# Two chained cross-attention layers: late weights staged elsewhere, loads and key rows as list steps, output rows in two parts

## The chip, the cores and the metric

The kernel runs as one program on the 8 cores of a Trainium2 chip. Each core works on 4 of the 32 batch elements and repeats everything that depends on the weights alone; no core talks to another. The time is device microseconds of the slowest core, the median of several runs.

Five engines have queues of their own and meet only at semaphores: TensorE (PE: matmuls and transposes), VectorE (DVE), ScalarE (ACT), GpSimd (POOL) and SyncE (SP, which here only issues DMAs). An engine works through its queue in order, so an instruction that waits holds up all that stands behind it. ACT and POOL issue DMAs too.

## The reference

Per batch element x is 112 x 320, the context 375 x 512 for the kernel (77 text tokens and 298 image tokens), and there are 20 heads of 16 channels. Layer 0 feeds layer 1:

```python
# layer 0
q, k, v       = x @ Wq, text @ Wk, text @ Wv
k_ip, v_ip    = ip @ Wk_ip, ip @ Wv_ip
text_out      = softmax(q_h @ k_h.T * scale) @ v_h
text_probs    = softmax(q @ k.T * scale)                 # over all channels, no heads
sem           = (text_probs @ text) @ ip.T * scale
ip_out        = (softmax(q_h @ k_ip_h.T * scale + 0.5 * sem) * spatial_mask) @ v_ip_h
x             = (text_out + ip_out) @ Wout + bout + x
# layer 1: keys of the other tokens, 8 image tokens under a mask made from boxes
x             = (sdpa(q, k, v) + sdpa(q, k_ip, v_ip, mask)) @ w_out + b_out + x
```

## The kernel before

**The order.** One table of text, `ORDER`, names every step as `batch.step.layer.index`. `all_periods` walks it once per engine, and each engine issues its own part of a step (`step_of_pe`, `step_of_dve`, `step_of_act`, `step_of_pool`, `step_of_sp`). So the table fixes the order of every queue, and moving a name moves it on each queue that has a part in it. Batches overlap: while layer 1 of batch b computes its exponentials, the projections of batch b+1 stand between them.

**One batch.** `ctx` splits the context into a high and a low part (products are three matmuls: hi x hi, hi x lo, lo x hi). `kt` and `k.0.m` give layer 0's keys, `q` the queries, `v` the values (`begin.v...` is the first half of one), `tp`, `gram`, `tpT`, `sem`, `semT` the semantic term. `qs` and `ks` copy queries and keys by DMA into the stacked tiles `q_st` and `k_st` (L385; SP or POOL issues them). `max.lay.h` computes the scores of one head (L1128) and DVE takes the row maxima (L801, L805, L806). `mT` transposes 24 or 16 rows of maxima; ACT copies them into `max_rows`, and two DMAs (L408, both from SP) put them into rows of `q_st`, so that the following `exp` matmuls (L1144) subtract them. `exp` writes scores; in layer 0 DVE adds the semantic term (L818) and ACT exponentiates (L608), in layer 1 ACT alone (L614). `pv` multiplies with the values (L1167), ACT copies to `att`. `oT.0` to `oT.2` transpose the outputs (L1024), DVE normalises them (L830 to L843) and adds the two parts (L849), `hsT` transposes the result, ACT copies it to `rowT` (L554), `out` multiplies with `wo` (six matmul records at L1014), DVE adds the residual (L862). In layer 0 `xT` and `q.1` follow, in layer 1 `store`.

**The first batch.** Its weights come from HBM while it starts: eight matrices, two halves each, `load.0` to `load.15` (320 KB a half; L436). A half lands in one of seven stages, four in the buffer `prob`, three in the buffer `wo`. `weight.w` then makes the high part on ACT (L537) and the low part on DVE (L723, w below 5) or POOL (L958). A load into a stage that was used waits until the low part of the last user is made. Matrices in the order of loading: k_text0, k_ip0, k_text1, v_ip0, v_text0, v_text1, k_ip1, v_ip1. `prob` is also where the exponentials go, so the first `exp` on DVE waits for the low part of all eight. `wo` gets its own weights (L497) after that.

The loads 0 to 11, the constants, x and `wq[0]` (the query weights, 576 KB) are issued at the head of SP's queue, ahead of the table; `load.12` to `load.15` stand in the table. Four small rows of constants for the keys (`aux`) are loaded and stacked at the head of POOL's queue.

Of the kernel before, what the change touches and what calls it, by code (L numbers as in the profile page):

```python
# [55 lines left out]
0.max.0.7 0.max.0.16 0.ks.0.3 0.k.1.0 0.mT.0.0 0.weight.6 0.max.0.17 0.begin.k.1.1 0.max.0.18 0.max.0.19 0.max.0.12 0.k.1.1
0.max.0.13 0.weight.7 0.begin.v.1.0 1.next 0.max.0.14 0.max.0.15 0.v.1.0 0.begin.v.1.1 0.mT.0.1 0.ip.1 0.masks.0 0.v.1.1
0.v.1.2 0.ipk.1 0.mask.1 0.residual.0 0.exp.0.0.0 0.exp.0.0.1 0.exp.0.0.2 0.exp.0.1.0 0.ks.1.0 0.exp.0.1.1 0.exp.0.1.2
0.ks.1.1 0.exp.0.2.0 0.pv.0.0 0.exp.0.2.1 0.exp.0.2.2 0.pv.0.1 0.exp.0.3.0 0.exp.0.3.1 0.ipkT.1 0.wo.0 0.exp.0.3.2 0.pv.0.2
0.exp.0.4.0 0.exp.0.4.1 0.exp.0.4.2 0.ks.1.2 1.ctx.0.0 0.pv.0.3 1.ctx.0.1 0.ks.1.3 0.pv.0.4 0.oT.0.0 0.wq.1 0.extra 0.oT.0.1  # L60
0.oT.0.2 0.kip 1.ctx.0.2 0.masked 1.kt.0 0.ipv.1 0.hsT.0 1.qs.0.0 0.qs.1.0 0.qs.1.1 1.v.0.0 0.out.0 1.q.0 0.xT.1 1.k.0.0
0.q.1 1.k.0.1 1.k.0.2 0.qs.1.2 1.v.0.1 0.max.1.0 0.max.1.8 1.tp.0 1.begin.v.0.2 0.max.1.2 0.max.1.10 1.tpn.0 1.v.0.2
0.qs.1.3 0.max.1.4 1.gram.0 1.ks.0.0 0.max.1.6 0.max.1.16 1.qs.0.1 1.ks.0.1 1.begin.v.0.3 0.max.1.18 1.qs.0.2 1.v.0.3
0.max.1.12 1.tpT.0 0.mT.1.0 0.max.1.14 1.sem.0 1.begin.k.1.0 0.mT.1.1 1.max.0.0 1.max.0.1 1.k.1.0 1.max.0.8 1.begin.k.1.1
# [1309 lines left out]
```

## Time and profile before

| | us |
|---|---|
| median of 3 runs | 303.39 (302.38 to 303.43) |
| the profiled execution | 300.99 |
| its span on the slowest core (core 5) | 299.2 |
| spans of the eight cores | 296.4 to 299.2 |

The span runs from the first to the last instruction of a core. PE is busy in 277.3 us of it (93%), DVE in 185.8, ACT in 137.7, POOL in 60.5. Matmuls are pipelined, so a busy PE is not a PE at its peak.

### The profile page before, as it was taken

The page shows a single profiled execution, that of the slowest core. Times are in us where ns is not written, and L with a number is a line of the kernel's source. Part 1 is how long each engine was busy: PE and PEld are TensorE (multiplying, and loading weights), DVE is VectorE, ACT ScalarE, POOL GpSimd, SP SyncE. Part 2 cuts the span into 40 slices and gives each one's busy share as a digit, 9 for nine tenths or more (in the row PEclk, how much of TensorE's full clock was granted, in tenths as well). Part 3 has the DMA queues.
Part 4 walks back from the last instruction along what each step waited for, and adds up shares of the span by engine and source line. Part 5 has one row for each costly group of instructions (what it writes and reads, how often), then busy time and mean ns, then how long its engine had stood idle before and what let it go on. Part 6 is the DMA issues. An engine that isn't in the chain of part 4 may idle for free.

```text
span 299.2 us, 7264 instructions; the slowest of 8 cores (296.4 to 299.2 us)
## 1 busy us (share of the span) xinstructions
PE 277.3 (93%) x2842; PEld 243.4 (81%) x2842; DVE 185.8 (62%) x573; ACT 137.7 (46%) x311; POOL 60.5 (20%) x109
## 2 busy tenths in 40 slices
PE   5595899989799999999999999999999998899997
PEld 3495689769689988988999988898987887696875
DVE  3845277775047877866349787654398986217733
ACT  2454416584231267674322486644311267344760
POOL 1815166100027300000165000000391001040000
PEclk9799979999999999999999999999999999999999
DMA  6996952108847510562175221513573102570001
GB/s 167 302 288 143 234 137 87 64 21 202 191 94 184 131 26 16 129 196 71 41 190 140 70 84 29 135 37 87 123 178 80 29 2 53 107 174 4 5 4 38
DMA packets 22052, 32.10 MB, mean 107 GB/s; under 512 B 5596, under 2 KB 17338, under 8 KB 22011
## 3 DMA queue, kind: packets, MB, share of 16 engines
q1 hardware_dynamic: 17442, 22.66, 29.8%
q0 software_dynamic: 3552, 7.83, 11.4%
q10 hardware_dynamic: 1024, 1.15, 1.3%
q8 instruction: 23, 0.38, 0.5%
q14 instruction: 11, 0.09, 0.1%
HBM read 11.93 MB, written 0.57 MB: 42 GB/s over the span
## 4 chain that ended last, share of the span: by engine, by line
PE 67%; DVE 11%; DMA 11%; ACT 4%; SPq 4%; issue 2%; POOL 0%; DVEq 0%; POOLq 0%
PE ring_banks L1014 36%; PE outputs_pair L1167 9%; PE ring_banks L1128 7%; PE ring_banks L1144 7%; PE ring_banks L1024 4%; DMA prob<-in_w_v_text_dram 4%; DVE row_max L801 3%; SPq L385 3%; DMA wq<-in_Wq_dram 3%; ACT prob L608 2%; DMA ctx_in<-in_ctxT_dram 2%; DMA xT_in<-in_xT_dram 2%; DVE prob L818 2%; PE ring_banks L1275 2%; PE outputs_pair L1128 1%
## 5 line engine op out<-in xcount | busy, mean ns | idle before, releaser
L1014 PE MATMUL ring_banks<-w_hi,ctx_hi 128*125 128x320 f32 (+1 forms) x128 | 42.1, 329 | 6.1 <-issue 5.4
L1144 PE MATMUL ring_banks<-q_st,k_st 103*125 103x224 f32 x240 | 42.3, 291 | 1.1 <-DVE k_lo L771 0.3
L1128 PE MATMUL ring_banks<-k_st,q_st 96*112 96x376 f32 (+1 forms) x130 | 38.8, 361 | 1.9 <-DVE row_max L806 0.9
L1014 PE MATMUL ring_banks<-w_lo,ctx_hi 128*125 128x320 f32 (+1 forms) x128 | 40.1, 313 | 0.0
L1014 PE MATMUL ring_banks<-w_hi,ctx_lo 128*125 128x320 f32 (+1 forms) x128 | 40.0, 312 | 0.0
L818 DVE TENSOR_TENSOR prob<-ring_banks,semT 125x448 f32<-125x448 f32 x60 | 34.2, 617 | 8.9 <-PE ring_banks L1144 7.5
L1167 PE MATMUL outputs_pair<-prob,val 125*17 125x112 f32 x1280 | 37.4, 260 | 2.2 <-ACT prob L608 1.9
L1144 PEld LDWEIGHTS ring_banks<-q_st,k_st 103*125 103x125 f32 x240 | 33.3, 188 | 6.6 <-issue 3.5
L608 ACT ACTIVATE prob<-prob 125x448 f32<-125x448 f32 x60 | 32.7, 577 | 11.3 <-DVE prob L818 11.2
L806 DVE CUSTOM_DVE_ANT_0 ring_banks<-ring_banks,sem_f 112x298 f32<-112x298 f32 x80 | 37.2, 465 | 0.0
L1167 PEld LDWEIGHTS outputs_pair<-prob,val 125*17 125x17 f32 x1280 | 28.5, 97 | 8.3 <-ACT prob L608 3.9
L385 POOL DMA_DIRECT2D q_st<-q_hi x16 | 8.8, 555 | 125.8 <-ACT q_hi L528 124.9
L614 ACT ACTIVATE prob<-ring_banks 125x448 f32<-125x448 f32 x60 | 29.5, 545 | 5.9 <-PE ring_banks L1144 5.5
L1014 PEld LDWEIGHTS ring_banks<-w_hi,ctx_hi 128*125 128x125 f32 (+1 forms) x128 | 23.7, 185 | 8.3 <-issue 6.4
L801 DVE TENSOR_REDUCE row_max<-ring_banks 112x2 f32<-112x734 f32 x25 | 22.9, 916 | 10.6 <-PE ring_banks L1128 10.4
L1014 PE MATMUL ring_banks<-ctx_hi,w_hi 128*128 128x298 f32 (+2 forms) x80 | 27.2, 339 | 0.0
L1128 PEld LDWEIGHTS ring_banks<-k_st,q_st 96*112 96x112 f32 (+1 forms) x130 | 21.0, 179 | 7.4 <-DVE row_max L806 2.6
L1014 PE MATMUL ring_banks<-ctx_hi,w_lo 128*128 128x298 f32 (+2 forms) x80 | 25.9, 324 | 0.0
L1014 PE MATMUL ring_banks<-ctx_lo,w_hi 128*128 128x298 f32 (+2 forms) x80 | 25.9, 323 | 0.0
L805 DVE TENSOR_REDUCE row_max<-ring_banks 112x1 f32<-112x77 f32 x80 | 18.6, 232 | 9.2 <-PE ring_banks L1128 8.9
L1014 PEld LDWEIGHTS ring_banks<-w_lo,ctx_hi 128*125 128x125 f32 (+1 forms) x128 | 23.7, 185 | 0.1
L1014 PEld LDWEIGHTS ring_banks<-w_hi,ctx_lo 128*125 128x125 f32 (+1 forms) x128 | 23.5, 184 | 0.1
(145 smaller groups left out, 477.3 us busy)
## 6 DMA issues: line engine op xcount, KB each, us to landing
ctx_in<-in_ctxT_dram SPq DMA_DIRECT2D x4, 752.0 KB, 5.3
k_st<-k_hi POOLq DMA_DIRECT2D x16, 141.0 KB, 3.1
k_st<-k_hi SPq DMA_DIRECT2D x16, 141.0 KB, 2.6
...
```

Of the source, the lines that this page charges most:

```text
L385: queue.dma_start(words(st)[32 * third:32 * third + 32, j:PAIRS:QUADS, :], part[32 * quad:32 * quad + 32, 0:n, :])\
L608: nc.scalar.activation(dst, dst, ACT.Exp).then_inc(prob_done, 1)
L614: nc.scalar.activation(dst, bank(b, "exp", 1, g, c)[0:CT, 0:GROUP_W], ACT.Exp).then_inc(free(b, "exp", 1, g, c), 1)
L801: nc.vector.tensor_reduce(row_max[:, text:text + 2], t[0:S, :, IP1:T], AX_X, ALU.max)
L805: nc.vector.tensor_reduce(row_max[:, text:text + 1], t[0:S, IP0:T], AX_X, ALU.max)
L806: nc.vector.tensor_tensor_reduce(t[0:S, 0:IP0], t[0:S, 0:IP0], sem_f[:, 0:IP0], 1.0, LEAST, ALU.add, ALU.max, row_max[:, image:image + 1]) ...
L818: nc.vector.tensor_tensor(prob[0:CT, n % 2, c * GROUP_W:(c + 1) * GROUP_W].rearrange("p (h s) -> p h s", h=4), bank(b, "exp", 0, g, c)[0:C ...
L1014: last = nc.tensor.matmul(dst, *terms[t], start=(t == 0), stop=(t == n - 1))
L1024: last = nc.tensor.transpose(dst, src, identf[0:n, 0:n])
L1128: last = nc.tensor.matmul(t[0:S, 0:TP], q_st[place][0:rows, p, r * S:r * S + S], k_st[place][0:rows, p, :], start=True, stop=True)
L1144: last = nc.tensor.matmul(t[0:CT, r * PAIR_W:r * PAIR_W + PAIR_W], k_st[place][0:K_EXP, p, c * CT:c * CT + CT], q_st[place][0:K_EXP, p, :] ...
L1167: last = nc.tensor.matmul(pv[n % 2][32 * j:32 * j + PV_W, a * S:a * S + S], val[0:CT, place_of(b, lay), u, h * PV_W:h * PV_W + PV_W], prob ...
```

## The change

- **Stages.** `load.12` to `load.15` use only the three stages in `wo` (`stage_of`); `ip_in` moves from `prob` to the unused end of `att`. The first `exp` on DVE then waits for six matrices instead of eight.
- **Free steps.** Constants, x, `wq[0]` and `load.0` to `load.11` are steps of the table now; so are the two DMAs that stack the key rows (`aux.0`, `aux.1` on POOL).
- **Output rows in two parts.** `oT.1` is followed at once by the addition of the first 256 columns, `hsT` is two steps (two chunks, then one), each with its own ACT copy, and `out` has a first part (`begin.out`) of two chunks and a second of one.
- **Maxima.** `MAX_ROWS_BY = ("ACT", "SP")`: of the two DMAs of each `mT` ACT issues the first.
- **The table** is new from end to end.

```diff
-MAX_ROWS_BY = ("SP", "SP")
+MAX_ROWS_BY = ("ACT", "SP")
...
-0.ctx.0.0 0.ctx.0.1 0.qs.0.0 0.weight.0 0.ctx.0.2 0.warm.0 0.ks.0.0 0.weight.1 0.kt.0 0.weight.2 0.k.0.0 0.k.0.1 0.weight.3
+0.consts 0.ks.0.0 0.ctx.0.0 0.ctx.0.1 0.aux.0 0.weight.0 0.ctx.0.2 0.load.0 0.warm.0 0.weight.1 0.load.1 0.ks.0.1 0.ks.0.2
...
+        MIDDLE = 2 * 6
+
+        def stage_of(n):
+
+            return n % STAGES if n < MIDDLE else 4 + (n - MIDDLE + 1) % 3
...
+        def chunks_of(step):
+
+            return ((0, KC - 1), (KC - 1, KC))[step[2]] if step[0] == "hsT" else (0, KC)
...
             def load_weight(n):
                 if n >= STAGES:
 
-                    sp.wait_ge(weight_lo_done, n - STAGES + 1)
+                    user = [m for m in range(n) if stage_of(m) == stage_of(n)][-1]
+                    if user < 2 * LATE:
+                        sp.wait_ge(weight_lo_done, user + 1)
+                    else:
+                        sp.wait_ge(late_lo_done, user - 2 * LATE + 1)
...
             load(0)
-            for n in range(0, 4):
-                load_weight(n)
-            sp.dma_start(consts[:, :], c_const).then_inc(const_loaded, 16)
-            for n in range(4, 6):
-                load_weight(n)
-            load_x(0)
-            sp.dma_start(wq[:, 0], Wq[0]).then_inc(wq_loaded[0], 16)
-            for n in range(6, len(LOADS) - 4):
-                load_weight(n)
...
             def rows_transposed(b, *step):
+                first, end = chunks_of(step)
                 act.wait_ge(*filled(b, *step))
-                copy(rowT[:, :, :], bank(b, *step)[:, 0:KC * S].rearrange("p (k s) -> p k s", k=KC)).then_inc(free(b, *step), 1)
+                copy(rowT[:, first:end, :], bank(b, *step)[:, first * S:end * S].rearrange("p (k s) -> p k s", k=end - first))\
+                    .then_inc(free(b, *step), 1)
...
-                if n == 2:
+                if n > 0:
 
                     dve.wait_ge(*freed(b, *step))
-                    for part, dst in zip(hs2, (hs[:, 0:MOST * DH], hs[:, MOST * DH:C])):
-                        last = nc.vector.tensor_tensor(dst, dst, part, ALU.add)
-                    last.then_inc(hs_done, 1)
+                    dst = (hs[:, 0:MOST * DH], hs[:, MOST * DH:C])[n - 1]
+                    nc.vector.tensor_tensor(dst, dst, hs2[n - 1], ALU.add).then_inc(hs_done, 1)
...
-                        dve.wait_ge(*split_done(len(WEIGHTS) - 1))
-                        dve.wait_ge(ip_lo_done, 1)
+                        dve.wait_ge(weight_lo_done, 2 * LATE)
+                        dve.wait_ge(*split_done(MIDDLE // 2 - 1))
...
+            def output(b, lay, half):
+                evacuated(b, "hsT", lay, half)
+                if half == 0:
+                    if b == 0:
+                        pe.wait_ge(wo_loaded[lay], 16)
+                    claim(b, "out", lay)
+                t = bank(b, "out", lay)
+                for k in range(*chunks_of(("hsT", lay, half))):
+                    last = nc.tensor.matmul(t[0:S, 0:C], rowT[:, k, :], wo[:, lay, k, :], start=(k == 0), stop=(k == KC - 1))
+                if half == 1:
+                    last.then_inc(full(b, "out", lay), 1)
```

SP's queue from its start, before. `wq` is the query weights, the other names are the stages and the weight matrices:

```order
L426 DMA ctx_in<-in_ctxT_dram 128x1504
L436 DMA prob<-in_w_k_text0_dram 128x640 x2
L436 DMA prob<-in_w_k_ip0_dram 128x640 x2
L442 DMA consts<-in_const_dram 128x135
L436 DMA wo<-in_w_k_text1_dram 128x640 x2
L429 DMA xT_in<-in_xT_dram 128x336
L446 DMA wq<-in_Wq_dram 128x1152
L436 DMA wo<-in_w_v_ip0_dram 128x640
L436 DMA prob<-in_w_v_ip0_dram 128x640
L436 DMA prob<-in_w_v_text0_dram 128x640 x2
```

The same queue, as the change has it:

```order
L441 DMA ctx_in<-in_ctxT_dram 128x1504
L511 DMA consts<-in_const_dram 128x135
L455 DMA prob<-in_w_k_text0_dram 128x640 x2
L444 DMA xT_in<-in_xT_dram 128x336
L455 DMA prob<-in_w_k_ip0_dram 128x640 x2
L455 DMA wo<-in_w_k_text1_dram 128x640
L455 DMA prob<-in_w_v_text0_dram 128x640
L455 DMA wo<-in_w_k_text1_dram 128x640
L455 DMA prob<-in_w_v_ip0_dram 128x640
L455 DMA wo<-in_w_v_ip0_dram 128x640
L455 DMA prob<-in_w_v_text0_dram 128x640
L455 DMA wo<-in_w_k_ip1_dram 128x640
L509 DMA wq<-in_Wq_dram 128x1152
```

The second half of v_text0 (`load.9`) moved between the halves of k_text1 (`load.4`, `load.5`), and `wq[0]` moved from behind `load.5` to behind `load.12`.

ACT's queue around the first exponentials (L608) of batch 0, before. `w_hi<-prob` is `weight.7`, the last matrix:

```order
L537 CAST w_hi<-prob 128x2x320 x2
L528 ACTIVATE val<-ring_banks,consts 125x20x16
L528 ACTIVATE max_rows<-ring_banks 16x112
L702 CAST q_st1<-prob 128x128
L579 COPY val<-ring_banks 125x20x16 x2
L677 COPY ip_v<-ring_banks 32x320
L686 COPY mask_rows<-ring_banks 20x112
L635 DMA x_mid<-in_x_dram 112x320
L608 ACTIVATE prob<-prob 125x448 x7
```

The same place, as the change has it (L624 is the exponential, `w_hi<-wo` is `weight.7`):

```order
L595 COPY val<-ring_banks 125x20x16
L624 ACTIVATE prob<-prob 125x448 x2
L551 CAST w_hi<-wo 128x2x320 x2
L595 COPY val<-ring_banks 125x20x16
L624 ACTIVATE prob<-prob 125x448
L693 COPY ip_v<-ring_banks 32x320
L542 ACTIVATE max_rows<-ring_banks 16x112
L419 DMA q_st0<-max_rows 1x8x112
L624 ACTIVATE prob<-prob 125x448 x3
```

The first two exponentials now stand ahead of `weight.7` and the third behind it; the value copies of `v.1.2` and the copy of `ipk.1` moved between the exponentials, and an ACT DMA follows each copy to `max_rows`.

## Rows read from the trace of the kernel before

**Rows 1.** Who waited for whom, PE, core 5: us in total, times, longest.

```profile
PE ring_banks L1014 <- issue: 7.0, 3, 3.0
...
PE outputs_pair L1167 <- ACT prob L608: 1.9, 2, 1.1
...
PE ring_banks L1024 <- DVE hs L849: 0.7, 1, 0.7
...
PE ring_banks L1014 <- DMA wq<-in_Wq_dram: 0.5, 1, 0.5
```

**Rows 2.** The same view on core 7.

```profile
PE ring_banks L1014 <- issue: 2.7, 3, 2.0
PE ring_banks L1128 <- DMA q_st<-q_lo: 2.6, 1, 2.6
...
PE ring_banks L1014 <- DMA xT_in<-in_xT_dram: 0.9, 1, 0.9
```

**Rows 3.** Timeline, PE, batch 0's first products: start us, us, line, tiles, [idle before <- releaser].

```profile
18.01 0.42 PE L1014 MATMUL ring_banks<-ctx_hi,w_hi 128*128 128x376 f32 x1
...
20.22 2.20 PE L1014 MATMUL ring_banks<-xT_in,wq 128*128 128x112 f32 x18
...
23.07 0.41 PE L1014 MATMUL ring_banks<-w_hi,ctx_hi 128*125 128x320 f32 x1 [0.65 <-DVE w_lo L723]
...
24.94 0.30 PE L1014 MATMUL ring_banks<-ctx_hi 128*78 128x298 f32 x1
...
29.14 0.38 PE L1014 MATMUL ring_banks<-w_hi,ctx_hi 128*125 128x320 f32 x1 [2.39 <-issue]
```

**Rows 4.** Timeline, SP's DMA issues.

```profile
6.52 0.78 SPq L446 DMA_DIRECT2D wq<-in_Wq_dram  x1
...
69.28 1.13 SPq L497 DMA_DIRECT2D wo<-in_Wo_dram  x2
```

**Rows 5.** Timeline, DVE: low parts of k_ip0 and of the queries, first maximum.

```profile
11.98 1.55 DVE L723 TENSOR_TENSOR w_lo<-prob,w_hi 128x640 fp32r<-128x640 f32 x2
...
28.54 0.50 DVE L785 SCALAR_TENSOR_TENSOR q_all_lo<-ring_banks,q_all_hi 128x336 fp32r<-128x336 f32 x1
...
36.32 0.24 DVE L805 TENSOR_REDUCE row_max<-ring_banks 112x1 f32<-112x77 f32 x1 [3.13 <-PE ring_banks L1128]
```

**Rows 6.** Line L446, the load of wq[0].

```profile
DMA to landing us min/median/max: 12.3/12.3/12.3
```

**Rows 7.** DMA issues: tiles, queue, count, KB each, median us from issue to landing.

```profile
ctx_in<-in_ctxT_dram SPq DMA_DIRECT2D x4, 752.0 KB, 5.3
...
wo<-in_w_k_ip_dram SPq DMA_DIRECT2D x2, 320.0 KB, 4.5
```

**Rows 8.** Busy time by stretch: PE, PEld, DVE, ACT, POOL, granted clock, DMA share, GB/s.

```profile
11.00:12.00 1.00, 0.52 (x2) 0.54 (x3) 1.00 (x3) 0.74 (x2) 1.00 (x1) 0.50 1.03 274
27.00:29.00 2.00, 0.00 (x0) 0.00 (x0) 1.53 (x4) 1.09 (x4) 0.36 (x2) 1.00 0.85 204
39.00:40.00 1.00, 1.00 (x4) 1.00 (x4) 1.00 (x7) 0.00 (x0) 1.00 (x1) 0.50 0.80 131
```

**Rows 9.** Timeline, PE and ACT, exponentials and output of batch 0, layer 0.

```profile
56.18 0.46 PE L1144 MATMUL ring_banks<-q_st,k_st 103*125 103x224 f32 x2
...
57.43 3.26 ACT L608 ACTIVATE prob<-prob 125x448 f32<-125x448 f32 x6 [0.53 <-DVE prob L818]
...
67.37 0.96 PE L1167 MATMUL outputs_pair<-prob,val 125*17 125x112 f32 x32 [1.13 <-ACT prob L608]
...
76.77 1.57 PE L1014 MATMUL ring_banks<-wo,rowT 128*112 128x320 f32 x5 [1.61 <-issue]
```

**Rows 10.** Line L408, the DMAs of the row maxima: ns min/median/max.

```profile
L408 SPq DMA_DIRECT2D q_st<-max_rows x32: 636/734/891, 46.2 to 282.5; - x32
```

**Rows 11.** Timeline, the end.

```profile
293.89 0.44 ACT L554 COPY rowT<-ring_banks 128x336 f32<-128x336 f32 x1 [4.33 <-PE ring_banks L1024]
...
294.38 1.87 PE L1014 MATMUL ring_banks<-wo,rowT 128*112 128x320 f32 x6 [0.53 <-ACT rowT L554]
```

More of the change, by code:

```diff
@@ L56 @@
[L56 to L64, printed above, removed]
-1.max.0.9 1.k.1.1 1.max.0.2 0.exp.1.0.0 0.exp.1.0.1 1.max.0.3 0.exp.1.0.2 0.exp.1.1.0 1.max.0.10 1.ks.0.2 0.exp.1.1.1
@@ new lines @@
+0.kt.0 0.x 0.weight.2 0.k.0.0 0.k.0.1 0.weight.3 0.load.2 0.k.0.2 0.weight.4 0.q.0 0.aux.1 0.load.3 0.v.0.0 0.gram.0
+0.load.4 0.ks.0.3 0.load.9 0.tp.0 0.v.0.1 0.load.5 0.begin.v.0.2 0.tpn.0 0.tpT.0 0.v.0.2 0.sem.0 0.max.0.0 0.load.7
+0.max.0.1 0.load.6 0.max.0.8 0.load.8 0.semT.0 0.weight.5 0.begin.k.1.0 0.max.0.9 0.max.0.2 0.max.0.3 0.load.12
+0.begin.v.0.3 0.max.0.10 0.wq.0 0.max.0.11 0.qs.0.0 0.ones.0 0.qs.0.1 0.v.0.3 0.max.0.4 0.qs.0.2 0.load.10 0.max.0.5 0.k.1.0
+0.begin.k.1.1 0.residual.0 0.max.0.6 0.load.11 0.max.0.7 0.max.0.16 0.qs.0.3 0.weight.6 0.k.1.1 0.begin.v.1.0 0.max.0.17
@@ new lines @@
+0.qs.1.1 1.q.0 0.begin.out.0 0.out.0 1.kt.0 0.xT.1 1.k.0.0 0.q.1 1.k.0.1 1.k.0.2 1.v.0.0 0.max.1.0 0.max.1.8 1.tp.0
+0.max.1.2 1.gram.0 0.max.1.10 0.max.1.4 0.qs.1.2 1.v.0.1 1.tpn.0 0.max.1.6 0.max.1.16 1.tpT.0 1.qs.0.0 1.begin.v.0.2
+0.max.1.18 1.sem.0 0.mT.1.0 1.v.0.2 1.qs.0.1 0.max.1.12 0.max.1.14 1.begin.k.1.0 1.k.1.0 0.mT.1.1 1.max.0.0 1.qs.0.2
+1.begin.k.1.1 1.qs.0.3 1.max.0.1 1.begin.v.0.3 1.max.0.8 1.max.0.9 1.max.0.2 1.k.1.1 1.max.0.3 0.exp.1.0.0 1.v.0.3
+1.max.0.10 0.exp.1.0.1 1.max.0.11 0.exp.1.0.2 0.exp.1.1.0 1.max.0.4 0.exp.1.1.1 1.max.0.5 0.pv.1.0 0.exp.1.1.2 1.max.0.6
@@ new lines @@
+0.begin.out.1 1.exp.0.4.2 0.out.1 1.v.1.1 0.store.1 1.pv.0.3 1.masked 1.pv.0.4 1.residual.0 1.oT.0.0 2.qs.0.0 1.oT.0.1
+2.qs.0.1 1.ks.1.3 1.oT.0.2 2.q.0 1.hsT.0.0 1.v.1.2 1.qs.1.0 1.hsT.0.1 2.ctx.0.0 1.ks.0.2 1.begin.out.0 2.ctx.0.1 1.out.0
+1.ks.0.3 2.ctx.0.2 2.kt.0 1.xT.1 1.kip 1.qs.1.1 2.k.0.0 1.q.1 2.k.0.1 2.k.0.2 2.v.0.0 1.max.1.0 1.max.1.8 2.begin.v.0.1
+1.max.1.2 2.v.0.1 1.max.1.10 2.ks.0.0 2.begin.v.0.2 1.max.1.4 1.max.1.6 2.v.0.2 1.max.1.16 2.tp.0 1.max.1.18 2.tpn.0
+1.qs.1.2 2.gram.0 1.max.1.12 1.max.1.14 1.mT.1.0 2.tpT.0 2.begin.k.1.0 2.k.1.0 2.sem.0 1.mT.1.1 2.max.0.0 2.qs.0.2 2.max.0.1
@@ L100 @@
+3.out.1 2.fill.7.324
 """
@@ L124, in __init__ @@
         for b, step in steps:
-            if step[0] in self.NO_BANK:
+            if step[:2] == ("begin", "out"):
+                step = step[1:]
+            if step[0] in self.NO_BANK or (b,) + step in self.slot:
                 continue
@@ L536, in split @@
                     act.wait_ge(weight_loaded[n], 16)
-                    copy(half_weight(w_hi, n), stage[n % STAGES]).then_inc(weight_hi_done, 1)
+                    copy(half_weight(w_hi, n), stage[stage_of(n)]).then_inc(weight_hi_done, 1)
             def ctx_split(b, c):
```

112 lines of the change are left out of this document (55 added, 57 removed).

## Prediction

> **What bounds the kernel now.** I read the spans first: the slowest core, core 5, spans 299.2 us, and PE is busy in 93% of it. So a term counts only where PE stands still or runs at the lower clock. Next the view of who waited for whom, on PE [rows 1]: the largest entry is 7.0 us in three waits that the profile calls issue, all in the first 80 us; one is 2.4 us at 29.14 [rows 3], one 1.6 us at 76.77 [rows 9]. The later batches show little: a wait of 0.7 us on an output row on DVE, and another like it. Core 7 has less of the first kind and 2.6 us on the stacking of the low query parts instead [rows 2]. So each core loses several us while batch 0 starts, in different places, and the rest of the span is nearly full. The third view is the clock. It was at 0.50, that is 1.2 GHz, at 11 to 12 us, after PE had stood for 3.0 us, and again at 39 to 40 us, after a stretch in which PE waited between maxima; after the 2.4 us stop at 27 to 29 it stayed at 1.00 [rows 8].
>
> **The change, part by part, on core 5's times.**
>
> *Loads.* The new queue of SP holds `load.9` until the first low part of k_ip0 is made. That row ends its first half at about 12.8 [rows 5]; constants and x (236 KB) now come before, at the 274 GB/s of [rows 8] some 0.8 us, half of it caught up by then, so `load.9` is issued at about 13.3 and `load.5` 0.5 us later. A 320 KB load needs 4.5 us to land in a quiet queue, 752 KB need 5.3 [rows 7]; `load.5` follows `load.9` and lands near 18.7. The high part on ACT, 0.7, and the low part on DVE, 0.8 (half of the 1.55 of two [rows 5]), make it 20.5. The third key product needs that, and ran at 18.01 [rows 3]: 2.5 us late.
> *wq[0].* It stands behind `load.12`, which waits for the same low part. Before it was issued at 6.52 [rows 4] and took 12.3 us in the crowd [rows 6], so landed at 18.8. Now it is issued near 21.2, after 320 KB, and is 576 KB itself: with the quiet rates between 4.5 and 6.5 us, so it lands at 26 to 27.5. The queries start at about 27 in place of 20.22, 6.8 us late; PE stands some 4 us before them.
> *What comes back.* The stop of 2.4 us at 29.14 was the wait for a bank that the queries held until DVE's row at 28.54 had run [rows 3, 5]; in the new order `gram` and `tp` stand there instead and the stop goes. The 0.65 us that v.0.0 waited for its weights [rows 3] goes as well. PE's own work is the same, from start to start [rows 3]: k.0.2 2.2, q 2.2, v 1.87; by its twelve narrower matmuls gram some 1.6, by nine narrow ones tp 0.9. Counting on from 27.0 + 2.2: v.0.0 and gram to 32.6, tp 33.5, v.0.1 35.3, half of v.0.2 36.2, tpT and the rest 37.2, sem 37.8, and its copy on ACT 0.5. The first maximum on DVE moves from 36.32 [rows 5] to 38.4: **+2.1 us** on that queue.
> *Exponentials of batch 0.* They were the last thing PE came to, at 56.2, and v.1.2 (1.8), ipk (1.5) and mask stood ahead. PE then lacked work: fifteen exp steps and five pv are 3.2 + 4.5 us of matmuls in the 12.1 us from 56.2 to 68.3, at the pace of ACT's 0.54 us each [rows 9]. Now exp starts behind v.1.1. DVE needs 17 maxima of 0.54, two low keys, ones and ip: 11.8 us from 38.4, so 50.2; the row DMAs of the first maxima land about 2.5 us behind a transpose at 47.0. So exp starts at 50.5 to 51.5, about 5 us sooner. Not all of it is kept: `load.14` and `load.15` are issued behind the low part of load 12, at about 48.5, land at 53, and `weight.7` holds ACT until 54.7 with thirteen exponentials behind it. From there 13 x 0.54, five att copies, ipk, mask and others are 10.6 us: the stage ends at 65.3, with the last pv 66.2, where it was 68.3. **-2.0 us**, the 2.1 of above included, since DVE and PE had slack of that size. Its bounds: -5 if the loads land as soon as in the crowd of before, +0.5 if PE's clock falls in the 4 us stop and costs the 1.5 us that it cost at 11 to 14.
> *Output and queries of layer 1.* wo was issued at 69.28 behind two stacks [rows 4] and out.0 stood 1.6 us [rows 9]; now wo goes ahead of them, at about 57. wq[1] was waited for 0.5 us [rows 1]; now it is issued after the first stack. On core 5 this is -2.1; core 7 shows only part of it (2.7 of issue instead of 7.0 [rows 2]), and the slowest core decides: **-1.0**.
> *Later batches.* The x of batch 2 was waited for 0.9 us on core 7 [rows 2]; its load stands three stacks (six us of SP) earlier: **-0.5**. I take the rest of the new table at 0, bounds -2 and +2: PE has no named wait there to remove, and none is visible that the order must create.
> *Output rows in two parts.* Eight times, it matters where PE has no other work: batch 3's layer 0 (the wait of 0.7 on hs [rows 1] and its twin, of which the halves take some 0.6) and the end. There, DVE's work is the same; one transpose in place of three saves 0.2; the copy of 0.44 is two, the first hidden; but `begin.out` stands behind the last transpose, so four of the six out matmuls (1.25 of 1.87 [rows 11]) start only then. -0.45 to -0.75. Together **-1.1**. The cover is PE's wait for DVE; elsewhere the sixteen added small instructions lie beside matmuls.
> *Maxima by ACT.* One DMA of each of 16 pairs moves from SP to ACT; one costs 0.73 us of the queue [rows 10], and ahead of it ACT waits for its own copy, about 0.25. Behind it stand exponentials of the other layer and value copies, for which PE's pv and banks wait. SP issued a pair one after the other, so the rows land 0.7 sooner. ACT is busy 46% of the span: I take **+0.5**, bounds -1 and +8 (half of 16 x 0.98).
>
> The row shows 0.73 us of issue per DMA, nothing on the path of the bytes. The Trainium skill, DMA: Bandwidth & Descriptors, Issuing engines are not separate DMA queues, says that issuing from several engines only saves the sequencer's issue time. By that, the ACT part can bring at most the 0.7 us an mT, and by the bound of the rows the same; the trace agrees as far as it shows SP alone. The same page's rules for kernel authors advise to issue early, compute, and wait late; wq[0] is moved against it, and the 6.8 us above are what the rows give for it.
>
> **Sum.** -2.0 - 1.0 - 0.5 - 1.1 + 0.5 = -4.1 us. The profiled execution took 300.99, so 296.9; the median of the runs is 303.39, 2.4 above the profiled one, and the same difference gives **299.3**.
>
> **Rivals.**
> *The loads cost nothing.* If the bytes come as early as planned (less crowd ahead of k_text1 and k_ip0), PE stops neither before k.0.2 nor before q, and exp starts near 48: -5 in place of -2.0, and core 7's 2.6 us on q_lo [rows 2] go too. 296 or a little less. For: the DMA share near 1 in this stretch [rows 8] is the load of all bytes, and fewer are ahead. Against: the order of the queue.
> *The late wq[0] eats the gain.* The stop lowers the clock, as at 11 us, and the stacking of the queries, all behind wq[0], comes 5 us later, so that maxima wait for it as on core 7. Then the stage ends where it ended, and some of the other terms are lost on a core that never had those stops: 302.5, no measurable change. For: both stops exist in the trace. Against: ks.0.3 is sooner.
> *ACT becomes the limit: slower.* Sixteen times 0.73 + 0.25 = 15.7 us are added to ACT, in order, most of them between exponentials. If 0.26 us of each is exposed, the 4.1 are gone; at 0.4 each (+6.4 in place of +0.5, so +1.8) the time is 305.2. For: pv waited for ACT in batch 0 [rows 9]. Against: ACT is idle half of the time.
>
> **Chances.** Forecast 0.45 (297.5 to 301.8), loads free 0.15, wq[0] eats it 0.22, ACT the limit 0.18. 0.5% of 303.39, about what can be told from no change, is 1.5 us: faster is below 301.9. Faster 0.60, same 0.23, slower 0.17. The range reaches from 295.8 to 305.3.
>
> **What would show it.** In the changed kernel's profile PE's first query matmul stands at 26 to 28 with a stop of some 4 us ahead; the first maximum on DVE at 38 to 39; the first exp matmul at 50 to 52; an ACT stop before w_hi of 1 to 3 us near 53; no stop before out.0; the last pv of that stage ends near 66. Queries at 21 to 23 would say that the loads are free. A sum of PE waits on ACT well above the 1.9 us of now [rows 1], in batches 1 to 3, would say that ACT's DMAs cost. If the difference arises after 140 us and not in the first batch, my sum is wrong even where its total fits.

## The result and the profile after

The changed kernel takes **308.79 us** (median of four runs, 307.34 to 310.55); the kernel before, beside it, 303.06 (302.38 to 303.43). The ratio is 1.018 with a 95% interval of 1.013 to 1.022: slower by 5.3 to 5.7 us, where 299.3 was forecast. The profiled execution took 307.34. In some executions, whatever the kernel, the cores of one die run slower at a lower clock; they are left out of the ratios and of the medians of the experiments. The page, on the slowest core, core 4:

```profile
span 305.4 us, 7280 instructions; the slowest of 8 cores (295.6 to 305.4 us)
...
PE 283.3 (93%) x2842; PEld 248.3 (81%) x2842; DVE 187.4 (61%) x573; ACT 138.0 (45%) x319; POOL 60.7 (20%) x109
...
PEclk9975999966999999999999999999999999999999
```

PE is busy in 93% of the span again, so the page's shares say nothing. The clock row does: 0.5 from 23 to 31 us, 0.6 from 61 to 76. The eight spans were 296.4 to 299.2 us before; now they are 295.6 to 305.4. Their mean went from 298.2 to 300.9, the slowest by 6.2.

These are two single executions. Over 33 runs of the kernel before and 5 of the changed one (here and in experiment 1) the mean of the eight spans goes from 298.0 to 302.8 and the slowest from 301.1 to 306.3. So nearly all of the loss is on every core. That the cores differ more (8.4 us instead of 6.3) adds little. The profiled execution is the quickest of these five in its mean (300.9; the others 301.3 to 305.3), so what follows shows less than the whole loss.

Where it arises is read by following PE's milestones on all eight cores. Each number is a mean of eight (in brackets the smallest and the largest), read from PE's timelines; the last pv of a stage is taken at the start of its last matmul.

| | before | after |
|---|---|---|
| first query matmul | 20.1 (18.9-22.5) | 25.9 (24.1-27.2) |
| first exponentials' matmul | 55.8 (54.6-57.2) | 52.7 (49.7-54.3) |
| from there to batch 0's last pv | 12.1 (11.9-13.5) | 17.8 (15.9-19.7) |
| to layer 1's queries | 13.3 (12.5-15.0) | 11.5 (11.5-11.5) |
| to the last pv of batch 0, layer 1 | 35.5 (35.3-35.7) | 37.7 (37.2-38.6) |
| to the last pv of batch 1, layer 0 | 14.7 (14.6-14.7) | 15.2 (15.1-15.2) |
| to the last pv of batch 1, layer 1 | 48.0 (47.8-48.3) | 47.8 (47.5-48.1) |
| to PE's last matmul | 117.3 (116.8-118.9) | 116.7 (115.7-117.6) |

The exponentials start 3.1 us sooner and end 2.6 us later. Part of both is work that moved: PE has 223 matmuls in that stage where it had 194, with `v.1.2` and `ipk` among them. With them and without the masks the stage takes 14.5 us (experiment 3). So of the 5.7 us by which it grew, 2.4 are moved work and 3.3 are loss. In the same way 12 value products went from ahead of layer 1's queries to behind them. On core 0, which had no stop there, that is 1.0 us. It leaves 0.8 of the 1.8 us that the output gives back, and 1.2 of the 2.2 that the maxima of layer 1 take. The rest is nearly even. The difference arises before 120 us.

**The start.** PE on core 5, which answers to [rows 3]; then SP's issues and DVE's first maximum there [rows 4, 5]:

```profile
22.56 0.44 PE L1030 MATMUL ring_banks<-ctx_hi,w_hi 128*128 128x376 f32 x1 [2.27 <-DVE w_lo L739]
...
26.98 2.97 PE L1030 MATMUL ring_banks<-xT_in,wq 128*128 128x112 f32 x18 [2.03 <-DMA wq<-in_Wq_dram]
```

```profile
13.50 0.33 SPq L455 DMA_DIRECT2D prob<-in_w_v_text_dram  x1
...
22.90 0.43 SPq L509 DMA_DIRECT2D wq<-in_Wq_dram  x1
```

```profile
40.11 0.24 DVE L821 TENSOR_REDUCE row_max<-ring_banks 112x1 f32<-112x77 f32 x1 [3.82 <-PE ring_banks L1144]
```

PE stands twice, for the low part of the third weight and for wq[0]. Before, the same two rows stood at 18.01 and 20.22.

**The exponentials of batch 0.** First DVE on core 5, then POOL and PE there:

```profile
57.97 0.22 DVE L763 TENSOR_SCALAR inside<-box,consts 112x16 f32<-112x16 f32 x1
58.23 1.96 DVE L766 SCALAR_TENSOR_TENSOR inside<-box,consts,inside 112x16 f32<-112x16 f32 x3
60.22 1.40 DVE L770 TENSOR_SCALAR mask<-inside 112x16 f32<-112x16 f32 x1
...
61.87 1.68 DVE L834 TENSOR_TENSOR prob<-ring_banks,semT 125x448 f32<-125x448 f32 x3
```

```profile
58.28 3.30 POOL L974 TENSOR_TENSOR w_lo<-wo,w_hi 128x640 fp32r<-128x640 f32 x2 [5.41 <-ACT w_hi L551]
```

```profile
60.39 0.96 PE L1183 MATMUL outputs_pair<-prob,val 125*17 125x112 f32 x32
62.54 2.42 PE L1160 MATMUL ring_banks<-q_st,k_st 103*125 103x224 f32 x8 [1.19 <-DVE prob L834]
64.89 1.70 PE L1183 MATMUL outputs_pair<-prob,val 125*17 125x112 f32 x32
```

The masks, which before stood ahead of the exponentials, hold DVE for 3.9 us between two of its multiplications on this core, and for some 3 us on the others. Before, they held it for 1.5 us on core 5, and the three steps that take 1.96 us now took 0.80:

```profile
53.88 0.80 DVE L750 SCALAR_TENSOR_TENSOR inside<-box,consts,inside 112x16 f32<-112x16 f32 x3
```

PE runs out of work for 0.9 to 1.4 us on each core. Behind it, on core 5, the same 32 pv matmuls take 1.70 us instead of 0.96: the granted clock fell. On core 4, and on core 6 where it did not (stretch, PE, PEld, DVE, ACT, POOL, clock, DMA share, GB/s):

```profile
20.00:25.00 5.00, 4.26 (x13) 3.79 (x13) 2.95 (x5) 1.89 (x4) 0.00 (x0) 0.50 0.63 216
25.00:30.00 5.00, 4.74 (x23) 4.74 (x24) 2.11 (x3) 2.00 (x5) 3.81 (x7) 0.55 0.46 94
60.00:65.00 5.00, 3.81 (x58) 2.74 (x61) 4.36 (x11) 3.06 (x7) 0.49 (x1) 0.86 0.61 207
65.00:70.00 5.00, 5.00 (x66) 3.96 (x54) 2.27 (x4) 2.44 (x6) 0.00 (x0) 0.50 0.57 185
70.00:75.00 5.00, 4.96 (x78) 3.74 (x77) 1.40 (x4) 3.05 (x8) 0.47 (x2) 0.61 0.00 0
```

```profile
60.00:65.00 5.00, 4.42 (x107) 3.36 (x99) 3.45 (x7) 4.65 (x12) 0.00 (x0) 1.00 0.59 229
65.00:70.00 5.00, 4.82 (x63) 4.00 (x59) 2.90 (x10) 2.13 (x8) 0.47 (x2) 1.00 0.39 87
```

The three cores whose clock stayed at 1.00 from 60 to 75 us (0, 6 and 7) need 15.9 us for the stage. The other five read 0.66 to 0.77 and need 18.4 to 19.7. The profiles of experiments 2, 4, 7 and 10, which keep the masks there, pair in the same way: 15.8 to 16.2 us on cores at a clock of 1.00, 17.3 to 19.8 us below it. The stop of about 1 us stands on all cores, so it alone does not decide which of them fall; what does is open. Before, a stop of 1.13 us in this stage [rows 9] left the clock at 1.00 on seven cores. From 15 to 30 us the clock reads 0.66 to 0.89 on all eight.

**Layer 1's maxima.** PE on core 0 stands before the seventh maximum; POOL had issued the first key part's stack of batch 1 ahead of the query part that it needs:

```profile
94.56 0.57 PE L1144 MATMUL outputs_pair<-k_st,q_st 101*112 101x376 f32 x2 [1.99 <-issue]
```

```profile
86.25 1.13 POOL L396 DMA_DIRECT2D k_st<-k_hi  x2 [0.49 <-issue]
87.36 0.55 POOL L396 DMA_DIRECT2D k_st<-k_lo  x1
87.91 1.20 POOL L396 DMA_DIRECT2D q_st<-q_hi  x2
```

**The row DMAs and the end** [rows 10, 11], core 5 and core 4:

```profile
L419 SPq DMA_DIRECT2D q_st<-max_rows x16: 678/762/890, 51.2 to 284.6; - x16
L419 ACTq DMA_DIRECT2D q_st<-max_rows x16: 642/702/1248, 51.3 to 284.6; - x16
```

```profile
300.12 0.35 ACT L569 COPY rowT<-ring_banks 128x224 f32<-128x224 f32 x1 [4.17 <-PE ring_banks L1040]
```

```profile
300.56 1.84 PE L1206 MATMUL ring_banks<-wo,rowT 128*112 128x320 f32 x6 [0.39 <-ACT rowT L569]
```

### The profile page after: what moved, and what is told of

It is laid out like the page before. It is cut to its first block, busy times and chain, and to the rows that moved or that the text cites. A ratio compares the mean times of both kernels' runs of the same rounds, so it can differ in the third digit from the quotient of the medians.

```text
span 305.4 us, 7280 instructions; the slowest of 8 cores (295.6 to 305.4 us)
## 1 busy us (share of the span) xinstructions
PE 283.3 (93%) x2842; PEld 248.3 (81%) x2842; DVE 187.4 (61%) x573; ACT 138.0 (45%) x319; POOL 60.7 (20%) x109
## 4 chain that ended last, share of the span: by engine, by line
PE 68%; DVE 9%; DMA 9%; ACT 5%; SPq 5%; issue 3%; ACTq 1%; DVEq 0%
PE ring_banks L1030 29%; PE outputs_pair L1183 11%; PE ring_banks L1160 9%; PE ring_banks L1144 6%; PE ring_banks L1040 5%; SPq L396 5%; PE ring_banks L1206 4%; DMA wo<-in_w_k_text_dram 2%; PE outputs_pair L1144 2%; DMA ctx_in<-in_ctxT_dram 2%; DMA wo<-in_w_k_ip_dram 2%; ACT prob L624 2%; PE ring_banks L1297 1%; DMA wq<-in_Wq_dram 1%; ACT q_hi L542 1%
## 5 line engine op out<-in xcount | busy, mean ns | idle before, releaser
L1160 PE MATMUL ring_banks<-q_st,k_st 103*125 103x224 f32 x240 | 44.5, 299 | 1.3 <-DVE prob L834 0.9
L1144 PE MATMUL ring_banks<-k_st,q_st 96*112 96x376 f32 (+1 forms) x130 | 37.0, 351 | 5.0 <-issue 3.1
L1160 PEld LDWEIGHTS ring_banks<-q_st,k_st 103*125 103x125 f32 x240 | 35.2, 194 | 7.8 <-issue 3.8
L1183 PE MATMUL outputs_pair<-prob,val 125*17 125x112 f32 x1280 | 40.2, 273 | 0.2
L624 ACT ACTIVATE prob<-prob 125x448 f32<-125x448 f32 x60 | 32.5, 576 | 13.1 <-DVE prob L834 12.9
L1183 PEld LDWEIGHTS outputs_pair<-prob,val 125*17 125x17 f32 x1280 | 30.4, 102 | 6.7 <-issue 2.8
L1030 PE MATMUL ring_banks<-ctx_hi,w_hi 128*128 128x298 f32 (+2 forms) x80 | 27.5, 344 | 4.1 <-DVE w_lo L739 4.1
L817 DVE TENSOR_REDUCE row_max<-ring_banks 112x2 f32<-112x734 f32 x25 | 22.9, 915 | 11.9 <-PE ring_banks L1144 11.7
L1144 PEld LDWEIGHTS ring_banks<-k_st,q_st 96*112 96x112 f32 (+1 forms) x130 | 20.5, 176 | 9.8 <-issue 6.8
L1030 PEld LDWEIGHTS ring_banks<-w_hi,ctx_hi 128*125 128x125 f32 (+1 forms) x128 | 23.3, 182 | 4.4 <-issue 2.4
L787 DVE TENSOR_TENSOR k_lo<-ring_banks,k_hi 128x376 fp32r<-128x376 f32 (+1 forms) x20 | 10.6, 544 | 25.1 <-ACT k_hi L579 24.9
L1030 PEld LDWEIGHTS ring_banks<-w_lo,ctx_hi 128*125 128x125 f32 (+1 forms) x128 | 23.3, 182 | 0.2
```

The lines of the kernel that those rows point to most:

```text
L624: nc.scalar.activation(dst, dst, ACT.Exp).then_inc(prob_done, 1)
L817: nc.vector.tensor_reduce(row_max[:, text:text + 2], t[0:S, :, IP1:T], AX_X, ALU.max)
L1030: last = nc.tensor.matmul(dst, *terms[t], start=(t == 0), stop=(t == n - 1))
L1144: last = nc.tensor.matmul(t[0:S, 0:TP], q_st[place][0:rows, p, r * S:r * S + S], k_st[place][0:rows, p, :], start=True, stop=True)
L1160: last = nc.tensor.matmul(t[0:CT, r * PAIR_W:r * PAIR_W + PAIR_W], k_st[place][0:K_EXP, p, c * CT:c * CT + CT], q_st[place][0:K_EXP, p, :] ...
L1183: last = nc.tensor.matmul(pv[n % 2][32 * j:32 * j + PV_W, a * S:a * S + S], val[0:CT, place_of(b, lay), u, h * PV_W:h * PV_W + PV_W], prob ...
```

## The experiments

Ratios are to the kernel before, run on the same chip: it took 301.9 us beside experiments 1 to 4, 303.3 beside 5 to 8 and 303.4 beside 9 to 12. The list is the table that sets the order.

**1. The changed kernel again (after_again).** 

> The changed kernel once more, beside the edits of the same call, so that they can be compared on one chip. Every theory expects the same: 308 to 309 us, ratio to the kernel before about 1.018, with the granted clock under 0.9 between 60 and 80 us on several cores.

306.9 us (305.27 and 308.54), ratio 1.014 [1.002, 1.026]. The slowdown stands, with a wide interval.

**2. The loads as before (a_loads).**

```diff
-0.load.4 0.ks.0.3 0.load.9 0.tp.0 0.v.0.1 0.load.5 ...
+0.load.0 0.load.1 0.load.2 0.load.3 0.consts 0.load.4 0.load.5 0.x 0.wq.0 0.load.6 0.load.7 0.load.8 0.load.9 0.load.10
+0.load.11 0.ks.0.0 0.ctx.0.0 ...
```

> The changed kernel with the loads 0 to 11, the constants, x and wq[0] issued in the order of the kernel before. Theory L (the late load.5 and wq[0] cost the time): the first query matmul is back at 20 to 21 us, the first maximum at 33 to 36, the first exp matmul at 47 to 51, and the time falls by 4 us or more, to 304 or less. Theory M (DVE's masks inside the exponentials and the clock that falls there cost it): queries come early as well, but DVE reaches the masks 3 us sooner and stands PE still all the same, the clock falls in that stage, and the time falls by under 3 us, to 306 to 308.

303.73 us in one run, too few for a ratio. The queries start at 20.0 (18.8-21.6), the exponentials at 51.1 instead of 52.7. The stage still takes 17.4 (15.8-19.8). So the stage's own loss is another thing, as theory M had it, though the time is what theory L named. The late loads cost 1.6 us of start against the profile above, and more against others: experiments 3, 4, 6 and 7 load as late, and their exponentials start at 54.1, 55.1, 53.0 and 54.2. The price is 1.6 to 4 us. A further place appears: the stretch between the last pv of batch 0, layer 1 and that of batch 1, layer 0 takes 16.7 us (15.2-19.2); experiments 9 and 11 take that up.

**3. The masks ahead of the maxima (a_masks).**

```diff
-... 0.sem.0 0.max.0.0 0.load.7
+... 0.sem.0 0.masks.0 0.max.0.0
-... 0.load.14 0.exp.0.0.2 0.masks.0 0.ipk.1 0.mT.0.1
+... 0.load.14 0.exp.0.0.2 0.ipk.1 0.mT.0.1
```

> The changed kernel with the step masks moved on DVE from between the third and fourth exp step of batch 0 to ahead of the first maximum, where DVE waits. Theory M: PE no longer waits about 1 us for DVE near 61 us, the clock stays at 1.00 between 60 and 80 on most cores, and the time falls by 3 to 6 us, to 303 to 306. Theory L: the wait of 1 us goes and no more, 307 to 308.5.

303.7 us (nine runs), ratio 1.007 [1.003, 1.010], with all loads still late. The changed kernel had 1.018 at first and 1.014 in experiment 1, so the masks' place is worth 2 to 3.3 us. The stage takes 14.5 us on each of the eight cores, and the clock from 60 to 75 us is 1.00 on each. Theory M holds. In this profile the cores' spans lie within 3.1 us of each other, but over the nine runs within 3.1 to 9.8, so the edit does not make the cores alike. Core 4's clock, and its masks, now at 33 us with POOL idle:

```profile
65.00:70.00 5.00, 4.42 (x110) 3.39 (x109) 2.97 (x6) 4.16 (x12) 0.23 (x1) 1.00 0.97 278
```

```profile
33.12 0.23 DVE L763 TENSOR_SCALAR inside<-box,consts 112x16 f32<-112x16 f32 x1
33.38 0.79 DVE L766 SCALAR_TENSOR_TENSOR inside<-box,consts,inside 112x16 f32<-112x16 f32 x3
34.21 0.18 DVE L770 TENSOR_SCALAR mask<-inside 112x16 f32<-112x16 f32 x1
```

**4. All row DMAs on SP (a_sp).**

```diff
-MAX_ROWS_BY = ("ACT", "SP")
+MAX_ROWS_BY = ("SP", "SP")
```

> The changed kernel with both DMAs of the row maxima issued by SP again. Theory A (sixteen DMA issues on ACT hold up exponentials): faster by 2 us or more, to 306.5 or less. Theories L and M: within 1 us of the changed kernel.

310.5 us (three runs), ratio 1.027 [1.019, 1.036]. It overlaps experiment 1's interval. Taking the DMAs from ACT brings nothing: they were not the cost.

**5. Loads and masks together (a_loads_masks).** Both edits above.

> The changed kernel with both edits: loads, constants, x and wq[0] issued in the order of before, and DVE's masks ahead of the first maximum. If late loads and the masks in the exponentials cost in different places, the gains add up: queries at 20 to 21 us, first exp matmul at 47 to 51, clock 1.00 from 60 to 80 us, 299 to 301 us, faster than the kernel before by 0.5 to 1%. If each only lets the other's wait appear later, it stays with the better of the two, 303 to 304.

298.6 and 300.29 us in two runs, ratio 0.987 [0.979, 0.995]. The two edits together bring the changed kernel below the kernel before. Experiment 9 has the same two and shows them in the profile.

**6. Fillers in the exponentials (a_fill).** The masks stay; three groups of filler matmuls give PE more to do in the stage where it ran out of work.

```diff
+0.fill.6.901 0.exp.0.2.0
+0.fill.3.902 0.exp.0.3.1
+0.fill.3.903 0.exp.0.4.0
```

> The changed kernel, masks left where they are, with three groups of filler matmuls of no use (7, 4 and 4 of 128 columns) on PE inside batch 0's exponentials, where it waits; they add work and take none away. Theory C (the cost of the masks is the clock that falls while PE has little to do): the granted clock stays at 1.00 between 60 and 80 us on more cores than before, and the time falls by 2 to 4 us, to 305 to 306.5, though PE does more. Theory W (it is the wait itself): no change or slower, 308 to 310, since the wait for DVE is as long.

308.8 us (three runs), ratio 1.017 [1.010, 1.024]. The clock was 1.00 from 60 to 75 us on seven cores. Core 0, PE's first filler and a stretch:

```profile
62.76 0.49 PE L1295 MATMUL ring_banks<-consts 128*128 128x128 f32 x2 [1.02 <-DVE prob L834]
```

```profile
65.00:70.00 5.00, 4.56 (x86) 3.81 (x85) 3.38 (x6) 3.43 (x7) 0.00 (x0) 1.00 0.95 370
```

The stop for DVE is still there, 1.02 us ahead of the first filler, as theory W had it; the fillers stand behind it. So the same stop is not followed by a fall when PE has more to do after it. The stage takes 19.3 us (18.9-21.4), some 3.2 more than the changed kernel's cores at clock 1.00, and that is the fillers' own work. They cost as much as the fall does (2.5 to 3.8 us on the cores that it hits), so theory C's clock came and its time did not. The run does not price the clock by itself.

**7. The query part ahead of the key part on POOL (a_qs).**

```diff
-0.exp.1.2.0 0.exp.1.2.1 1.ks.0.0 1.max.0.7
+0.exp.1.2.0 0.exp.1.2.1 0.qs.1.3 1.ks.0.0 1.max.0.7
```

> The changed kernel with batch 0's fourth stacking of layer 1's queries put ahead of batch 1's first stacking of keys in POOL's queue, as in the kernel before. Theory Q (it is late there, and the seventh maximum of layer 1 waits for it): the stop of 1 to 2 us near 95 to 101 us goes, and the time falls by 0.7 to 2 us. Theories L and M alone: the stop at 95 to 101 us has another cause and stays, under 0.5 us.

306.1 us (nine runs), ratio 1.010 [1.007, 1.014]. On POOL of core 0 the query part's two rows are now issued first:

```profile
85.76 1.10 POOL L396 DMA_DIRECT2D q_st<-q_hi  x2 [0.54 <-issue]
...
87.38 1.17 POOL L396 DMA_DIRECT2D k_st<-k_hi  x2
```

The stop at the seventh maximum is gone, and the stretch takes 36.5 us (36.3-36.8) instead of 37.7. The 1.0 us left over the 35.5 of before is work: on core 0, 16 value products of each kind stand in the stretch where 12 stood. Against the changed kernel's first interval [1.013, 1.022] this one just overlaps, so in time the gain is likely, and in the trace it is plain.

**8. The old list on the new code (b_table).** The whole list of before, with the new steps at the old places and loads 12 to 15 in number order.

> The code of the changed kernel (output rows in two parts, late weights in the stages of wo, maxima half by ACT, loads and key rows as steps) with the table of the kernel before; only the new steps stand in it where their work stood before, and the last four loads in the order 12 to 15. If the new table costs the time, this is as fast as before or better by the two-part output rows, 301 to 303. If the new code costs it, 306 or more.

312.5 us, ratio 1.031 [1.024, 1.037]: slower than both. The stage takes 12.1 us as before, but exponentials start at 59.5, and the stretch from batch 1's last pv to the end takes 120.1 in place of 117.3. By the expectation's words the new code costs the time. But experiment 9 runs the new code below the kernel before, so the code does not cost it under every list. One misfit shows in the trace. In the new code load 15 lands in the stage of load 12 and waits for it, and in the old list `weight.7`, which needs it, stands ahead of the exponentials. ACT on core 0:

```profile
54.78 0.73 ACT L551 CAST w_hi<-wo 128x640 fp32r<-128x640 f32 x1 [3.14 <-DMA wo<-in_w_v_ip_dram]
```

How much of the loss that is, and what the rest is, stays open.

**9. Loads, masks and query part together (a_loads_masks_qs).** The three edits of 2, 3 and 7.

> The changed kernel with three pieces of its list put back as they were before the change: loads 0 to 11, the constants, x and the first query weight are issued at the start in the old order; the masks are worked out on DVE before the first maximum; the store of the last query part (qs.1.3 of batch 0) stands ahead of batch 1's first key store on POOL. The first two alone gave 298.6 and 300.3 us in undisturbed runs (ratio 0.987 to before), with a PE stop of 0.5 to 1.1 us left at the seventh maximum of layer 1. Theory A (the losses are separate and add up: late loads, masks inside the exponentials, the query store behind the key store): the stop at the seventh maximum goes on every core, another 1 to 2 us off, so 297 to 299 us, ratio 0.978 to 0.986. Theory B (what is left is set by a later place, so removing the stop only moves the wait): 299 to 301 us, and the stretch from the end of the first layer's outputs of batch 1 to the second's stays at 15 to 19 us with a PE stop at the exponentials for the maxima's rows.

**299.88 us** (six runs, 298.63 to 301.24), ratio 0.988 [0.985, 0.992], beside 303.4 before. It is below both kernels. The stage takes 14.5 us (14.4-14.6) and the clock from 60 to 75 is 1.00 on all cores. The stop at the seventh maximum is gone, but another stays, as theory B had it: the stretch to the last pv of batch 1, layer 0 takes 16.3 us (15.2-17.3). SP, then PE, on core 6:

```profile
112.87 0.54 SPq L441 DMA_DIRECT2D ctx_in<-in_ctxT_dram  x1
113.45 0.43 SPq L444 DMA_DIRECT2D xT_in<-in_xT_dram  x1
116.20 0.70 SPq L419 DMA_DIRECT2D q_st<-max_rows  x1
```

```profile
121.20 0.48 PE L1160 MATMUL ring_banks<-q_st,k_st 103*125 103x224 f32 x2 [1.87 <-DMA q_st<-max_rows]
```

**10. The query weight alone (a_wq).**

```diff
-... 0.v.0.1 0.load.5 0.begin.v.0.2
+... 0.v.0.1 0.load.5 0.wq.0 0.begin.v.0.2
```

> The changed kernel with only the first query weight's load put back to its old place behind load 5; the weights' own loads stay where the change put them. In the changed kernel the query product starts at 24.1 to 27.2 us (19 to 22 before), behind two stops of PE: for the low half of the third weight and for the query weight. Theory A (the weight's late load is the larger part): the query product starts at 22 to 25 us, still behind the weight, the first maximum at 36 to 39, and the time falls by less than 1.5 us, to 306 to 309. Theory B (the query weight alone is what is late): the query product starts at 20 to 22 us, the first maximum near 35, and the time falls by 3 us or more, to 303 to 306 us as when all loads were put back.

308.9 us, ratio 1.019 [1.015, 1.024], as slow as the changed kernel. The queries start at 25.2 (23.3-27.5) and the first maximum at 41.4 (39.4-43.5), later than either theory said; the time is theory A's. The wait for wq[0] is gone on every core. The one for the third weight grew, to 3.3 us in the mean from 2.0. Core 5:

```profile
20.12 0.44 PE L1030 MATMUL ring_banks<-ctx_hi,w_hi 128*128 128x376 f32 x1 [2.55 <-DVE w_lo L739]
...
23.65 2.46 PE L1030 MATMUL ring_banks<-xT_in,wq 128*128 128x112 f32 x18
```

So putting back wq[0] alone does not pay. With the other loads put back too (experiment 2) the queries start at 20.0.

**11. Batch 2's load behind the maxima's rows (a_all4).** Experiment 9, and besides:

```diff
-2.next 0.exp.1.4.2 ... 1.v.1.0 1.mT.0.1
+0.exp.1.4.2 ... 1.v.1.0 1.mT.0.1 2.next
```

> As a_loads_masks_qs, and besides the load of batch 2's inputs (step 2.next, 752 KB and 168 KB on SP's queue) stands behind the step that stacks the second half of batch 1's maxima (1.mT.0.1) and no longer ahead of it. In several kernels of this study PE stopped for 0.5 to 2.3 us before exponentials of batch 1, released by the landing of those rows: with two pieces put back, on core 4 the load was issued at 115.1 us, the rows at 118.4 us, and PE waited until 123.8 us; the clock then read 0.71 for 5 us. Theory N (the 920 KB ahead of them make the rows late): no PE stop for those rows on any core, the stretch between the ends of the outputs of layer 1 of batch 0 and layer 0 of batch 1 is 15.0 to 15.5 us on all cores instead of up to 19, and the kernel is 1 to 2 us below a_loads_masks_qs: 295.5 to 298 us, the cores within 3 us of each other. Rival (the rows are late for another reason, their own two issues or the key stores around them): stops stay, and the time is within 0.5 us of a_loads_masks_qs. Rival 2 (batch 2's inputs now come late): a new PE stop before batch 2's first product, near 133 us, slower than a_loads_masks_qs by 1 us or more.

The stretch is 15.2 us on each of the eight cores. Core 6, SP and PE:

```profile
115.92 0.70 SPq L419 DMA_DIRECT2D q_st<-max_rows  x1
116.72 0.69 SPq L441 DMA_DIRECT2D ctx_in<-in_ctxT_dram  x1
```

```profile
120.17 0.45 PE L1160 MATMUL ring_banks<-q_st,k_st 103*125 103x224 f32 x2
```

This is what theory N expected: without the 920 KB ahead of the rows the stretch is 1.1 us shorter in the mean of eight cores (16.3 to 15.2), and on core 6 the stop of 1.87 us is gone. It is one profile, though. With the load ahead of the rows the stretch is 15.2 on every core in the changed kernel and in experiments 3 and 7 too, and 16.3 to 17.3 in the mean in experiments 2, 4, 6, 9 and 10. So the order makes the rows late in some executions only, and that it is the order is likely and not proved. One stop of 1.2 us for such rows stays, in another stage, on core 7. The time, 299.6 us, ratio 0.987 [0.982, 0.992], is that of experiment 9. PE's mean end moved by 0.3 us only: the exponentials ended 0.4 later here, and the last stretch took 0.4 more. Theory N's price missed, and of the rival only the number, "within 0.5 us", held.

**12. The masks alone, in the kernel before (b_masks).**

```diff
-... 0.mT.0.1 0.ip.1 0.masks.0 0.v.1.1 0.v.1.2 0.ipk.1 0.mask.1 0.residual.0 0.exp.0.0.0
+... 0.mT.0.1 0.ip.1 0.v.1.1 0.v.1.2 0.ipk.1 0.residual.0 0.exp.0.0.0 0.exp.0.0.1 0.exp.0.0.2 0.masks.0
+... 0.exp.0.4.2 0.mask.1 0.ks.1.2
```

> The kernel before with one part of the change alone: the step that works out the masks on DVE (and the PE step that turns them) stand inside batch 0's exponentials, at the places that they have in the changed kernel. Nothing else differs. Before, the stretch from the first exponentials' scores to the last outputs of batch 0 took 11.9 us on seven of eight cores. Theory A (the masks cost DVE's own time there, and the shortfall then halves PE's clock for a stretch): the stretch grows by 1.4 us or more on every core and by 3 to 5 us on those cores where the granted clock falls between 60 and 75 us, the time rises by 2 to 4 us, to 305 to 307 us. Theory B (the masks matter only together with the earlier exponentials of the changed kernel, which start while maxima and a late weight are still being worked on): the stretch grows by 1.4 us at most, the clock stays at 1.00, and the time is within 1.5 us of before, since DVE's masks are no longer in its way ahead of the exponentials.

307.09 us (305.3 to 308.23), ratio 1.012 [1.007, 1.016]. Moving the masks, and PE's `mask.1` behind them, costs about 3.5 us by itself. The stage takes 16.6 us (14.7-17.9) instead of 12.1, and the clock from 60 to 75 is below 1.00 on all eight cores, 0.55 to 0.91. Core 4: who PE waited for between 50 and 80 us, DVE's masks, the clock.

```profile
PE ring_banks L1144 <- DVE prob L818: 1.6, 1, 1.6
```

```profile
57.61 0.79 DVE L750 SCALAR_TENSOR_TENSOR inside<-box,consts,inside 112x16 f32<-112x16 f32 x3
```

```profile
60.00:65.00 5.00, 5.00 (x72) 3.70 (x72) 2.33 (x5) 3.20 (x8) 0.00 (x0) 0.50 0.00 0
65.00:70.00 5.00, 5.00 (x47) 3.93 (x46) 2.44 (x5) 2.24 (x7) 0.46 (x2) 0.50 0.07 18
```

A stop of 1.6 us on the same place of every core, and 1.2 GHz for some ten us behind it on this one. Theory A holds: the stage grows by 2.6 to 5.8 us, a little past the 3 to 5 that it named at a lower clock.

## Why the prediction was wrong, step by step

**The steps that held.** wq[0]'s term: on core 5 it was issued at 22.90 and landed 4.0 us later, and the queries start at 26.98, where 27 was worked out; on the other cores 24.1 to 27.2. The stop at the output: 0.4 to 1.6 us on four cores before and on none now; the stretch is 1.8 us shorter in the mean, 0.8 of it not moved work, where -1.0 was taken. The rival of ACT as the limit: refuted by experiment 4; a DMA costs ACT 0.70 us, and behind 140 us PE on core 4 waits 1.3 us for ACT, as it did before. The rival of free loads: refuted, the queries start at 24.1 to 27.2 and not at 21 to 23. The difference arises in the first batches, as the last falsifier asked, so the sum is to be corrected and not replaced.

**The rival of the late wq[0]** saw a part. The clock read 0.66 to 0.89 from 15 to 30 us, and the late loads cost 1.6 to 4 us of start (experiment 2). It is not the whole: with the loads as late and the masks moved the ratio is 1.007 (experiment 3), and the masks' new place costs 3.5 us without any late load (experiment 12).

**The step that failed: "Exponentials of batch 0 ... -2.0 us".** It held three numbers.
The start. 50.5 to 51.5 was worked out; it was 52.7 in the mean, 53.9 on core 5, and 53.0 to 55.1 in the mean in experiments 3, 4, 6 and 7. The third key product came at 22.56 and not at 20.5, which the wait for wq[0] hid. The first maximum stood at 40.11 on DVE, not 38.4: the queries alone took 2.97 us, not 2.2, at a falling clock. Then 13.8 us to the first exponentials where 12.6 were counted, with an `ip` subtraction of 1.61 us on DVE under POOL's subtraction.
The stage. From the start to the last pv, 15.2 us were worked out, and 17.8 measured. The step listed "mask and others" inside 10.6 us of ACT's chain and did not count DVE's chain, where the 1.5 us of masks lie between multiplications for which ACT and PE wait. Experiment 3 gives the price in the stage: 17.8 to 14.5.
The clock. It was a bound, +0.5, on the early stop only. It did fall at the start, and again in the exponentials, after a stop of about one us. The five cores on which it fell there need 2.5 to 3.8 us more than the other three (18.4 to 19.7 against 15.9). Experiment 12 shows the stop and the fall without any other part of the change. What the clock alone costs, with the masks in place, no run isolates.
In place of -2.0 the stage's end moved by +2.6 in the mean and by 4.8 between the latest cores of the two profiles (69.1 to 73.9).

**"Later batches ... -0.5" failed too**, within its bounds. No order was seen that must create a wait. One did: the key part ahead of the query part on POOL (experiment 7, 1.2 us of the stretch). A second one probably did in some executions: batch 2's load ahead of the maxima's rows on SP (experiments 9 and 11, 1.1 us in the mean). Both could be read from the list: what stands in front of a short, awaited DMA on its queue.

**"Output rows in two parts ... -1.1"** was too large. At the end PE waits 0.39 us for the copy in place of 0.53, the copy takes 0.35 in place of 0.44, and the last six output products 1.84 us against 1.87. The working had the first copy hidden. It is not: on core 4 the first addition ends at 298.98, but PE is in batch 2's output products until 299.88, and the three transposes still run in one go. In batch 3's layer 0 the 0.7 us that PE waited for the output row [rows 1] is gone, but at the output of batch 2's layer 0 PE waits 0.9 to 1.3 us for a copy to `rowT` on four cores, where it did not wait before. From the last pv of batch 1 to the end the mean gained 0.6, part of it work that now stands earlier.

**Core 5 and the slowest of eight.** The terms were worked out on core 5 and added, and one profiled execution was taken for the kernel. The stop behind the masks, 0.9 to 1.4 us, stands on every core, and the clock fell behind it on five. Which cores it hits changes from profile to profile: six in experiment 4, four in experiment 7, all eight in experiment 12.

The old, early order of the loads is worth about 4 us with the masks moved (303.7 us, ratio 1.007, against 298.6 and 300.29, ratio 0.987). The Trainium skill, DMA: Bandwidth & Descriptors, Rules for kernel authors, advises to issue a DMA early and to wait for it late; experiments 3 and 5 agree with it.
